# Graph attention over 2708 nodes: exp(2 adj) computed inside the attention's ScalarE program, and a third buffer of q and k parts

**Profile.** How to read it: one execution, slowest core, us unless ns; L and a number is a source line. 1 busy time by engine, 2 the same in 40 slices (tenths; PEclk the granted TensorE clock), 3 DMA queues, 4 the chain that set the end, 5 groups by cost and what they waited for, 6 DMA issues and landing times. The chain is left out here.

```text
span 7376.1 us, 180600 instructions
## 1 busy us (share of the span) xinstructions
PE 6381.1 (87%) x64196; PEld 1990.8 (27%) x64196; DVE 6003.8 (81%) x5907; ACT 6794.1 (92%) x5724; POOL 5864.1 (80%) x2845
## 2 busy tenths in 40 slices
PE   9558888888888888888888888888888888888886
PEld 4322222222222222222222222222222222222224
DVE  1658888888888888888888888888888888888886
ACT  1469999999999999999999999999999999999994
POOL 2348888888888888888888888888888888888882
PEclk9879999999999999999999999999999999999998
DMA  5441111111111111111111111101010101010103
GB/s 89 154 125 20 21 20 21 20 21 20 21 20 20 21 20 21 19 22 19 22 20 21 20 21 19 22 18 23 18 23 18 23 18 23 18 23 18 23 18 96
DMA packets 606181, 221.29 MB, mean 30 GB/s; under 512 B 461512, under 2 KB 575868, under 8 KB 605124
## 3 DMA queue, kind: packets, MB, share of 16 engines
q1 hardware_dynamic: 592724, 194.23, 12.5%
q0 software_dynamic: 12528, 14.78, 1.2%
HBM read 162.38 MB, written 61.20 MB: 30 GB/s over the span
## 5 line engine op out<-in xcount | busy, mean ns | idle before, releaser
L789 POOL TENSOR_TENSOR prob<-prob,weight 128x904 f32<-128x904 f32 x2688 | 5711.8, 2125 | 1059.8 <-ACT prob L841 1059.8
L823 DVE SCALAR_TENSOR_TENSOR prob<-adj_a,scores 128x904 f32<-128x904 bf16 x5376 | 5617.2, 1092 | 1032.8 <-PE scores L877 1028.0
L849 ACT ACTIVATE prob<-prob 128x1808 f32<-128x1808 f32 x2688 | 4652.4, 1731 | 124.4 <-DVE prob L823 124.0
L891 PE MATMUL sums<-prob,v_aug 128*9 128x339 f32 x43040 | 3613.5, 451 | 8.8 <-DVE o_sb L814 6.7
L877 PE MATMUL scores<-q_st,k_st 50*128 50x452 bf16 x16128 | 2458.3, 360 | 764.8 <-ACT prob L841 559.5
L841 ACT ACTIVATE prob<-scores 128x904 f32<-128x904 f32 x2688 | 2525.5, 940 | 47.0 <-PE scores L877 46.8
L877 PEld LDWEIGHTS scores<-q_st,k_st 50*128 50x128 bf16 x16128 | 739.7, 93 | 3192.6 <-issue 1282.8
L891 PEld LDWEIGHTS sums<-prob,v_aug 128*9 128x9 f32 x43040 | 906.8, 89 | 1606.7 <-issue 1582.4
L583 POOL TENSOR_TENSOR parts<-weight,parts 128x1024 bf16<-128x1024 f32 (+1 forms) x44 | 93.7, 2130 | 244.8 <-DVE parts L563 237.8
L914 PE MATMUL sums<-prob_left,v_left 128*9 128x339 f32 x2048 | 169.8, 448 | 0.0
L202 PE MATMUL ps<-adj_a,part 128*128 128x452 bf16 x504 | 139.7, 359 | 13.6 <-DMA weight<-in_adjT_dram 11.3
(11 more groups left out here) (112 smaller groups left out, 940.6 us busy)
## 6 DMA issues: line engine op xcount, KB each, us to landing
k_st<-k_d SPq DMA_DIRECT2D x256, 126.0 KB
k_st<-k_d SPq DMA_DIRECT2D x256, 84.0 KB
k_d<-parts SPq DMA_DIRECT2D x10, 1536.0 KB
q_d<-parts SPq DMA_DIRECT2D x10, 1536.0 KB
o_d<-o_sb SPq DMA_DIRECT2D x910, 11.9 KB
q_st<-q_d SPq DMA_DIRECT2D x640, 21.2 KB
q_st<-q_d SPq DMA_DIRECT2D x640, 21.1 KB
z<-o_d SPq DMA_DIRECT2D x21, 576.0 KB, 6.0
```

What stands on the lines that cost most here:

```text
L789: nc.gpsimd.tensor_tensor(p, p, weight[:, s % FULL], ALU.mult).then_inc(weighed, 1)
L823: nc.vector.scalar_tensor_tensor(out=prob[:, buffer(s), :, cols], in0=adj_a[:, t, :, cols], scalar=ADJ_GAIN, in1=S[:, 2 * u:2 * u + 2, 0:C ...
L849: nc.scalar.activation(p, p, ACT.Exp).then_inc(exps, 1)
L891: last = nc.tensor.matmul(O[32 * g:32 * g + H + 1, half, 0:QT], v_aug[:, par, t, :], prob[:, buffer(s), half, g * QT:(g + 1) * QT], start= ...
```

**Old kernel.**

| | before |
|---|---|
| measured time, median of 3 runs | 7376.9 us (7374.38 to 7381.36) |
| the profiled execution: its own time / its span | 7377.9 us / 7376.1 us |
| granted TensorE clock, mean | 0.983 |
| busy: PE, DVE, ACT, POOL | 6381.1, 6003.8, 6794.1, 5864.1 us |
| first k tile's copy to parts, last q store issued (timeline) | 215.8 us, 436.97 us |
| exp(2 adj) on ScalarE, first and last start | 454.3 us, 470.53 us |
| first scores of the attention loop | 493.97 us |

**Computes.**

```python
def _L0_gnn_ref(x, adj, W, b):
    x1 = jax.nn.swish((adj @ x) @ W + b)
    return jax.nn.swish((adj @ x1) @ W + b)

def _L1_gnn_ref(x, spatial_encoding, edge_encoding, Wq, Wk, Wv, Wo):
    n, d = x.shape                       # 2708, 128
    h = Wq.shape[0] // d                 # 8
    scale = d ** (-0.5)
    q = (x @ Wq.T).reshape(d, n, h)      # 128 "heads" of n x 8
    k = (x @ Wk.T).reshape(d, n, h)
    v = (x @ Wv.T).reshape(d, n, h)
    a = jnp.einsum('dnh,dmh->dnm', q, k) * scale
    a = a + spatial_encoding + edge_encoding
    a = jax.nn.softmax(a, axis=2)
    out = jnp.einsum('dnm,dmh->dnh', a, v)
    return out.reshape(n, h * d) @ Wo.T

def reference(x, adj, ...):
    x = _layernorm(x + _L0_gnn_ref(x, adj, W, b), axis=-1)
    x = _layernorm(x + _L1_gnn_ref(x, adj, adj, Wq, Wk, Wv, Wo), axis=-1)
    return x
```

**Patch.** The ScalarE instructions of `weigh` move into the ScalarE program of the first `attend`, ahead of its wait for the filled buffers; the copy of adj's last row lies in `prob_left` there, and GpSimd waits for all of `weight` before its loop. The block of its own is gone. In `project`, `parts` has three buffers of a pair instead of two, and ScalarE waits for the store of three pairs ago instead of two; the weights of k lie in the first buffer of `v_sb` to make room.

```diff
--- before.py
+++ after.py
@@ -407,11 +407,11 @@
         def spare(at, a, c):
             return keep["spare"][:, at:at + a * c].rearrange("p (a c) -> p a c", c=c)
 
-        w = {c: sb(f"w{c}", [D, CW]) for c in "kqv"}
-        parts = sb("parts", [128, 2, 24, 2, D], BF16)
+        parts = sb("parts", [128, 3, 24, 2, D], BF16)
         rem = spare(0, 2, CW)
         sq = spare(2 * CW, 2, CW)
         v_sb = spare(4 * CW, 2, CW)
+        w = {"k": v_sb[:, 0], "q": sb("wq", [D, CW]), "v": sb("wv", [D, CW])}
         bound = spare(6 * CW, T, D)
         guard = keep["spare"][:, 0:T * D].bitcast(BF16).rearrange("p (a t c) -> p a t c", a=2, c=D)
         ksq = sb("ksq", [128, D])
@@ -433,7 +433,7 @@
         rooted = sem("rooted")
         guard_steps = sem("guard_steps")
         v_cp = sem("v_cp")
-        stored = [sem(f"stored{j}") for j in range(2)]
+        stored = [sem(f"stored{j}") for j in range(3)]
         v_out = [sem(f"v_out{j}") for j in range(2)]
         guard_out = sem("guard_out")
         block = ctx.enter_context(nc.Block())
@@ -441,7 +441,7 @@
 
         def buffer(i):
 
-            return parts[0:rows(i % T), (i // 2) % 2, :, i % 2, :]
+            return parts[0:rows(i % T), (i // 2) % 3, :, i % 2, :]
 
         def by_partition(d):
 
@@ -454,7 +454,7 @@
         def stored_by(u):
 
 
-            return 16 * sum(2 if v % PAIRS == PAIRS - 1 else 1 for v in range(u % 2, u + 1, 2))
+            return 16 * sum(2 if v % PAIRS == PAIRS - 1 else 1 for v in range(u % 3, u + 1, 3))
 
         def v_out_by(t):
 
@@ -470,10 +470,10 @@
                     u, d = i // 2, dram[c + "d"][0:24]
                     if t < FULL:
                         sp.dma_start(by_partition(d)[:, :, (t - 1) * D:(t + 1) * D],
-                                     parts[:, u % 2].rearrange("p r t c -> p r (t c)")).then_inc(stored[u % 2], 16)
+                                     parts[:, u % 3].rearrange("p r t c -> p r (t c)")).then_inc(stored[u % 3], 16)
                     else:
-                        sp.dma_start(by_partition(d)[:, :, (t - 1) * D:t * D], parts[:, u % 2, :, 0]).then_inc(stored[u % 2], 16)
-                        sp.dma_start(remaining(d), parts[0:REST, u % 2, :, 1]).then_inc(stored[u % 2], 16)
+                        sp.dma_start(by_partition(d)[:, :, (t - 1) * D:t * D], parts[:, u % 3, :, 0]).then_inc(stored[u % 3], 16)
+                        sp.dma_start(remaining(d), parts[0:REST, u % 3, :, 1]).then_inc(stored[u % 3], 16)
                 if c == "q":
                     sp.wait_ge(v_cp, t + 1)
                     if t < FULL:
@@ -487,8 +487,9 @@
                 sp.dma_start(by_partition(row), guard[:, j:j + 1, 0:FULL].rearrange("p a t c -> p a (t c)")).then_inc(guard_out, 16)
                 sp.dma_start(remaining(row), guard[0:REST, j:j + 1, FULL]).then_inc(guard_out, 16)
             sp.wait_ge(guard_out, 64)
+            for u in range(2 * PAIRS - 3, 2 * PAIRS):
+                sp.wait_ge(stored[u % 3], stored_by(u))
             for j in range(2):
-                sp.wait_ge(stored[j], stored_by(2 * PAIRS - 2 + j))
                 sp.wait_ge(v_out[j], v_out_by(T - 2 + j))
 
         @block.tensor
@@ -525,8 +526,8 @@
             for i, (c, t) in enumerate(jobs):
                 sc = SCALE if c == "q" else 1.0
                 act.wait_ge(proj, i + 1)
-                if i >= 4 and i % 2 == 0:
-                    act.wait_ge(stored[(i // 2) % 2], stored_by(i // 2 - 2))
+                if i >= 6 and i % 2 == 0:
+                    act.wait_ge(stored[(i // 2) % 3], stored_by(i // 2 - 3))
                 nc.scalar.activation(buffer(i)[:, 0:8], by_row(bank(i)), ACT.Copy, scale=sc).then_inc(high, 1)
                 if i >= 2:
                     act.wait_ge(nsqd, i - 1)
@@ -609,30 +610,32 @@
     return nc.Fori(0, PASSES, engines=[eng.engine], hint_back_edge=True)
 
 
-def weigh(nc, keep):
-
+def weigh(nc, act, keep, last_row, done):
 
     adj_b = keep["adj_b"].rearrange("p t h n -> p t (h n)")
     weight = keep["weight"][:].rearrange("p t h n -> p t (h n)")
     n = FULL
-    with ExitStack() as ctx:
-        last_row = ctx.enter_context(nc.sbuf_tensor("last_row", [128, 2 * CH], BF16))
-        done = ctx.enter_context(nc.semaphore("weights_done"))
-        block = ctx.enter_context(nc.Block())
-
-        @block.scalar
-        def _(act):
-            nc.scalar.copy(last_row[:], adj_b[:, n - 1]).then_inc(done, 1)
-            act.wait_ge(done, 1)
-            steps, lo = 1, 0
-            while lo < n - 1:
-                hi = min((n + lo) // 2, n - 1)
-                nc.scalar.activation(weight[:, lo:hi], adj_b[:, lo:hi], ACT.Exp, scale=ADJ_GAIN).then_inc(done, 1)
-                steps += 1
-                act.wait_ge(done, steps)
-                lo = hi
-            nc.scalar.activation(weight[:, n - 1], last_row[:], ACT.Exp, scale=ADJ_GAIN).then_inc(done, 1)
-            act.wait_ge(done, steps + 1)
+    nc.scalar.copy(last_row, adj_b[:, n - 1]).then_inc(done, 1)
+    act.wait_ge(done, 1)
+    steps, lo = 1, 0
+    while lo < n - 1:
+        hi = min((n + lo) // 2, n - 1)
+        nc.scalar.activation(weight[:, lo:hi], adj_b[:, lo:hi], ACT.Exp, scale=ADJ_GAIN).then_inc(done, 1)
+        steps += 1
+        act.wait_ge(done, steps)
+        lo = hi
+    nc.scalar.activation(weight[:, n - 1], last_row, ACT.Exp, scale=ADJ_GAIN).then_inc(done, 1)
+    act.wait_ge(done, steps + 1)
+    return steps + 1
+
+
+def weigh_steps():
+
+    steps, lo = 2, 0
+    while lo < FULL - 1:
+        lo = min((FULL + lo) // 2, FULL - 1)
+        steps += 1
+    return steps
 
 
 def attend(nc, dram, keep, tag, flag=None):
@@ -669,6 +672,7 @@
         exps = sem("exps")
         pv = sem("pv")
         weighed = sem("weighed")
+        weights = sem("weights")
         id_made = sem("id_made")
         o_copied = sem("o_copied")
         stores = sem("stores")
@@ -780,6 +784,8 @@
                 nc.gpsimd.affine_select(out=twice[:], in_=twice[:], compare_op=ALU.not_equal, fill=ADJ_GAIN, base=0,
                                         pattern=[[-1, 128]], channel_multiplier=1).then_inc(id_made, 1)
                 pool.wait_ge(ready, 2)
+                if flag is None:
+                    pool.wait_ge(weights, weigh_steps())
                 pool.sem_inc(weighed, 2)
 
                 def heads(i, n):
@@ -832,6 +838,9 @@
         @block.scalar
         def _(act):
             with when(act, flag):
+                if flag is None:
+                    last_row = prob_left[:].rearrange("p a n -> p (a n)").bitcast(BF16)[:, 0:2 * CH]
+                    weigh(nc, act, keep, last_row, weights)
                 act.wait_ge(ready, 2)
                 act.sem_inc(exps, EXPS0)
 
@@ -1260,7 +1269,6 @@
             keep["yT"] = yT
             layer0(nc, dram, keep)
             project(nc, dram, keep)
-        weigh(nc, keep)
         attend(nc, dram, keep, "")
         with nc.sbuf_tensor("flag", [128, 1], I32) as flag:
             check_sums(nc, dram, flag)
```

**Outcome.** Change in run time: -0.55%.

The changed kernel takes 7338.29 us (median of 5 runs, 7336.19 to 7342.13), beside 7380.56 us for the kernel before, run in turn with it (7374.38 to 7382.59). The ratio is 0.9945 with a 95% interval of 0.993 to 0.996: 42 us, or 0.55%, faster. The profiled executions have spans of 7376.1 and 7334.4 us.

The account below looks back on a forecast made before the run. The prediction took VectorE to bound the k half, v's two buffers to hold the q half, and fill and loads to bound the first scores. 17 + 2 + 20 = 39 us, from 7376.9 to about 7338 us, range 7329 to 7355.

Parts of the forecast that it names:

- The third buffer gives 17 us in the k half: In the k half of `project`, the third buffer removes VectorE's losses of 3.41 us, about five times over 22 tiles: 17 us.
- The forecast's other case: In the k half, two stores on the queue only slow each other, the third buffer brings nothing, and the time is 7357 us.
- Another 2 us where the q half begins: At the start of the q half, the third buffer of parts gives perhaps 2 us more.
- Nothing else in the q half, as v's two buffers hold it: In the q half, ScalarE waits 51.9 us for v's two buffers; these stay two, so no gain is counted.
- The exponentials are hidden, 19.9 us: Ahead of the first scores, adj's exponentials run beside the 22.0 us of fill and loads, so the whole 19.9 us is removed.
- The attention loop unchanged: The change acts only ahead of the attention loop and leaves the loop as it is; no gain is counted there.
- The forecast's way to a slower result: ScalarE's or TensorE's loop program lies or starts differently; 128 heads take 0.5 us longer each, 64 us, for 7402; slower: 0.01.

**Why the prediction was right.**

In this part "the k half" is the first 22 tiles of `project`, "the q half" the other 22 with q and v.

The main cause: the changed kernel is faster because two waits ahead of the attention's loop are gone. In the k half VectorE, which sets the pace, no longer loses time behind ScalarE's wait for a buffer that is being stored; that stage ended 17.4 us earlier. And the exponentials of adj, 19.9 us in which VectorE, GpSimd and TensorE stood still, now run beside the fill of the attention's buffers; the stretch from their start to the first scores became 19.9 us shorter. Each alone brought its own part: the third buffer of parts alone took 7363.99 us and the exponentials inside the attention alone 7357.32 us, beside 7381.64 us for the kernel before. The two ratios, 0.9976 and 0.997, multiply to 0.9946, and both changes together measured 0.9945.

- **The third buffer gives 17 us in the k half. Right.** The prediction read that VectorE sets the pace there and loses 3.4 us of every four tiles, because ScalarE's square stands behind its wait for a stored buffer, and that a store of 7.0 us fits into 7.6 us of work. Four tiles went from 18.58 to 15.08 us, and VectorE's last reduction of k from 318.32 to 300.93 us, 17.39 us. The losses were six and not five, and together they were 17.0 us (25.8 us of waits for ScalarE's square, without the first, 8.8 us, which the changed kernel has too, 8.7 us, at its start). What counted was VectorE's idle time, not ScalarE's: ScalarE waited 59.1 us for stores of k in the kernel before, more than three times what their removal brought. The forecast's other case, that stores on the queue only slow each other and the buffer brings nothing (7357 us), did not come: the stores of the changed kernel took 6.9 us to land, as the 7.0 us read before, and the third buffer alone made the kernel 17.6 us faster. The Trainium skill, page "Perfetto Trace Analysis", section "Optimization Strategy", says that the same gap repeating on the engine that should be saturated can mean that the next tile finds no space in SBUF or PSUM, by the number of buffers or the size of the tiles. The trace agrees: VectorE's 3.4 us came back every four tiles and went with the third buffer.
- **Another 2 us where the q half begins. Wrong, it was 0.4 us.** The q half took 128.36 us before and 127.96 us after. ScalarE's wait of 3.87 us for a store of k in its third tile did go, but ScalarE then waited 4.48 us there for a store of v, and VectorE's wait for GpSimd's subtraction grew from 7.34 to 8.37 us.
- **Nothing else in the q half, as v's two buffers hold it. Right.** ScalarE's waits for v's stores stayed at 51.9 and 53.9 us. With the exponentials in the attention and two buffers of parts, a third buffer of v made the q half 116.7 instead of 128.8 us long (one trace of each), so v's buffers were the limit that came first.
- **The exponentials are hidden, 19.9 us. Right.** From their start to the first scores it took 41.93 us before and 22.00 us after. With VectorE's and GpSimd's fill held back until the exponentials were done, in the same block, it took 41.45 us and the kernel 7361.93 us. So 19.45 us come from the overlap and 0.48 us from the block that is gone. The exponentials ended 2.5 us before the first scores began: the fill and the loads, 22.0 us, stayed the longer chain.
- **The attention loop unchanged. Its instructions are, its time was 5.9 us shorter, and whether by the change is open.** From the first scores to the last copy of sums it took 6758.4 us before and 6752.5 us after. The forecast's way to a slower result, 0.5 us more for each of the 128 heads, did not come: 107 of them took 52.25 us in both kernels. The difference lies in the other 21. At every sixth head, where the program's loop turns and TensorE stands still for a moment (2.76 us at the first turn), TensorE's granted clock is at 1.2 GHz for about 3.4 us afterwards in most cases and stays at 2.4 GHz in the others; such a head takes 55.2 to 56.2 us with the slow stretch and 54.0 to 54.7 us without. Before there were 15 of these at the 20 turns and one in the last head, after the change 14 and none. The other kernels say this much: with the exponentials beside the fill and two buffers of parts the loop took 6753.3 us, and 6756.4 us with a third buffer of v as well; with the exponentials in a block of their own and three buffers of parts it took 6762.8 us, and 6757.5 us with the fill held back. So the three kernels that overlap have the three shortest loops, but with one trace of each kernel this may be chance, and no run here varies it alone.

The sum was 39 us; the marks show 37.7 us up to the first scores, and the loop and the end gave 3.9 us more. That the forecast of 7338 us met the measured 7338.29 us so closely was luck. It started from 7376.9 us, while the kernel before measured 7380.56 us when both were run together, 3.7 us more; and both together differ by 42.3 us, 3.3 us more than the sum. These two errors nearly cancelled.

**What to carry to other kernels.**

When a buffer is missing, price it by the idle time that reaches the engine that sets the pace, over one period of the pattern, not by the wait of the engine that stands before the buffer; then check that a store fits into the shortened period. A stage can have two such limits in different halves: the buffer added for one brings nothing where another tile's buffers are waited for longer, and when those are mended the first limit may come back. Work of one engine that needs only data already there can run beside the fills and loads of the next stage, and what it saves is the shorter of the two chains, here 19.9 us of 22.0.

**What the runs showed of the hardware.**

A block with one engine's program and its barrier cost little here. With a block of its own, the stretch from the start of the exponentials to the first scores took 41.93 us; inside the attention's block, but with the fill held back until they were done, it took 41.45 us. That is 0.48 us for the block, beside the 19.45 us that the overlap saved.

The page of the changed kernel gives the time from issue to landing of the k half's stores, 6.9 us for 1536 KB:

```profile
k_d<-parts SPq DMA_DIRECT2D x10, 1536.0 KB, 6.9
```

The Trainium skill, page "DMA: Bandwidth & Descriptors", section "Anatomy of one DMA — SWDGE (gpsimd) path", has a fit for DMAs that GpSimd issues: about 2.0 us, and on top the bytes over 436e3. By it 1536 KB would take 5.6 us, an estimate; the stores that SyncE issued here took 1.3 us more.

ScalarE did not suffer from the overlap: the five exponentials took 16.21 us both alone and beside the memsets of VectorE and GpSimd.

TensorE's granted clock followed its waits. In the k half it was 0.85 on the mean before (230 to 310 us), with waits of more than 5 us for VectorE in every period of four tiles, and 1.00 after (230 to 300 us), where its waits for VectorE were at most 1.7 us. The time of the stage did not come from this: VectorE set the pace in both, and what it waited for was ScalarE.
